# Transformer block on eight cores: TensorE transposes in the norm stage, another order of tiles and weight loads, GpSimd's squares one step later, four quantised token tiles in the norm stage, four in attention and eight in feed forward

### What does this kernel compute?

```python
xn = layernorm(x)                                  # x: 4 x 4096 x 1024
q  = xn @ Wq.T                                     # 8 heads of 256
kv = xn @ Wkv_down.T                               # rank 64
k, v = kv @ Wk_up.T, kv @ Wv_up.T
attn = softmax(q k^T / 16) v @ Wo.T
def fp4(x):                                        # blocks of 16 along the last dim
    scale = max(max|block| / 6, 1e-12)
    return grid[searchsorted(mid, |block|/scale)] * sign * scale
h   = silu(fp4(xn) @ fp4(w_gate).T) * (fp4(xn) @ fp4(w_up).T)   # w: 2816 x 1024
out = x + attn + fp4(h) @ fp4(w_down).T
```

### What was edited?

In the norm stage GpSimd writes the normalised tile instead of ScalarE; TensorE transposes it against an identity into PSUM, and ScalarE copies it from there to xnT. Wq, Wkv and Wku are loaded as plain float32 by the sync queue and converted to bf16 by GpSimd, where before GpSimd's own queue loaded them with a cast; Wvu and Wo still go that way, but their wait now stands at their first use. Tiles come in order, own tokens first, and the queries are spread over chunks 1 to 7. The norms' matmuls are packed, so that two maxima per chunk replace one for each result. Four token tiles (not eight) are quantised in the norm stage, four (not eight) under attention, eight in feed forward, one behind each of the first eight tiles. Under attention GpSimd's square of unit k waits until `from_grid(k - 1)` is over, when VectorE begins the maxima of unit k + 1; before it began as soon as unit k was divided. The first gate matmul waits for the gate and up units only, the down units are waited for one tile later.

```diff
+X_NOW = [2, 6, 10, 14]
+X_ATT = [0, 1, 3, 4]
+X_FFN = [5, 7, 8, 9, 11, 12, 13, 15]
+UNITS = [("x", t, 0, D) for t in X_NOW]
+UNITS += [("x", t, 0, D) for t in X_ATT]
+UNITS += [("g", i, 0, D) for i in range(22)] + [("u", i, 0, D) for i in range(22)]
+UNITS += [("d", i, c0, cl) for i in range(8) for c0, cl in HGR]
+for _t in range(16):
+    UNITS += [("h", _t, c0, cl) for c0, cl in HGR]
+    if _t < len(X_FFN):
+        UNITS.append(("x", X_FFN[_t], 0, D))
...
         def _(e):                                  # gpsimd, norm stage
-            for j in range(4):
-                e.dma_start(out=Wq_b[:, 4 * j:4 * j + 4, :], in_=Wq_view[:, 4 * j:4 * j + 4, :]).then_inc(d_wqj[j], 16)
+            for p in range(16):
+                e.wait_ge(s_rs, p + 1)
+                for a in range(2):
+                    t = 2 * p + a
+                    if t >= 4:
+                        e.wait_ge(s_tr, t - 3)
+                    e.tensor_scalar(out=xnb[t % 4][:, :], in0=xr[p % 3][:, a, :], scalar1=rstd[:, t:t + 1],
+                                    scalar2=nmr[:, t:t + 1], op0=ALU.mult, op1=ALU.add).then_inc(s_apply, 1)
+                if p in (2, 4, 6, 8):
+                    ...
+                    for c in range(4):
+                        op = e.tensor_copy(out=Wq_b[:, c, :], in_=Wq_f[j % 2][:, c, :])
+                    op.then_inc(s_wc, 1)
...
+            def square(k):                         # gpsimd, under attention
+                cl = UNITS[k][3]
+                e.wait_ge(s_w, k + 1)
+                e.wait_ge(s_qo, k)
+                e.tensor_tensor(out=Mb[k % 2][:, 0:cl], in0=win[k % 3][:, 0:cl], in1=win[k % 3][:, 0:cl],
+                                op=ALU.mult).then_inc(s_mp, 1)
-                    if k >= 2:
-                        e.wait_ge(s_qo, k - 1)
...
+            def transposes(p):                     # tensor
+                for t in (2 * p, 2 * p + 1):
+                    e.wait_ge(s_apply, t + 1)
+                    if t >= 2:
+                        e.wait_ge(s_trev, t - 1)
+                    for c in range(KC):
+                        mm = e.transpose(psT[:, (t % 2) * 1024 + c * 128:(t % 2) * 1024 + (c + 1) * 128],
+                                         xnb[t % 4][:, c * 128:(c + 1) * 128], ident[:, :])
+                    mm.then_inc(s_tr, 1)
...
+            for p in range(16):
+                transposes(p)
+                if p >= 2 and p % 2 == 0:
+                    chunk((p - 2) // 2)
+            chunk(7)
...
+            def evict_t(p):                        # scalar
+                for t in (2 * p, 2 * p + 1):
+                    e.wait_ge(s_tr, t + 1)
+                    e.activation(out=xnT[:, :, t * 128:(t + 1) * 128],
+                                 in_=psT[:, (t % 2) * 1024:(t % 2 + 1) * 1024].rearrange("p (c n) -> p c n", c=KC),
+                                 func=AF.Identity).then_inc(s_trev, 1)
...
+            for k in range(KF, NU):                # vector, feed forward
+                kind, t, g0, _ = UNITS[k]
+                if kind == "h":
+                    ...
+                else:
+                    load_normal(k)
+                to_grid(k)
+                if k > KF:
+                    from_grid(k - 1)
```

More of the change, by code:

```diff
@@ L33, with att_units, loads_before, queries_after @@
 VO_AT = [3, 4, 5, 6]
[L36 to L48, removed]
+X_NOW = [2, 6, 10, 14]
+X_ATT = [0, 1, 3, 4]
+X_FFN = [5, 7, 8, 9, 11, 12, 13, 15]
+UNITS = [("x", t, 0, D) for t in X_NOW]
+KA = len(UNITS)
+UNITS += [("x", t, 0, D) for t in X_ATT]
+UNITS += [("g", i, 0, D) for i in range(22)] + [("u", i, 0, D) for i in range(22)]
+K_GU = len(UNITS)
+UNITS += [("d", i, c0, cl) for i in range(8) for c0, cl in HGR]
+KF = len(UNITS)
+for _t in range(16):
+    UNITS += [("h", _t, c0, cl) for c0, cl in HGR]
+    if _t < len(X_FFN):
+        UNITS.append(("x", X_FFN[_t], 0, D))
+NU = len(UNITS)
+UNIT_OF = {u[:3]: k for k, u in enumerate(UNITS)}
+def att_units(it):
+    n = KF - KA
+    return range(KA + n * it // 16, KA + n * (it + 1) // 16)
+def loads_before(k):
+    return sum(1 for m in range(k % 3, k, 3) if m >= KA and UNITS[m][0] != "h")
+def queries_after(ci):
+    return [(j, ci - 1 - j) for j in range(4) if 0 <= ci - 1 - j < 4]
 def event(it):
@@ L136, in build_program @@
[L136 to L139, removed]
+    st = [at(f"st{i}", [128, 2, 2, 6], F32, R4 + 26624 + 96 * i) for i in range(2)]
+    mv = at("mv", [128, 32, 2], F32, R4 + 26816)
+    sd = at("sd", [128, 32], F32, R4 + 27072)
+    km = at("km", [128, 8], F32, R4 + 27200)
+    qm = at("qm", [128, 8], F32, R4 + 27232)
+    kmx = at("kmx", [128, 1], F32, R4 + 27264)
@@ L146, in build_program @@
[L146 to L153, removed]
+    xqT = [at(f"xqT{i}", [128, KC, 128], BF16, R4 + 30720 - 2048 * i) for i in range(2)]
@@ new lines, in build_program @@
+    const = at("const", [128, 168], F32, R4 + 30720)
+    ident = at("ident", [128, 128], BF16, R4 + 31392)
+    sel = at("sel", [128, 32], BF16, R4 + 31648)
+    selk = at("selk", [128, 128], BF16, R4 + 31712)
+    ones = at("ones", [128, 128], F32, R4 + 31968)
+    R5 = R4 + 32768
+    eps = at("eps", [128, 1], F32, R5)
+    negB = at("negB", [128, 8], F32, R5 + 32)
+    rstd = at("rstd", [128, 32], F32, R5 + 64)
+    nmr = at("nmr", [128, 32], F32, R5 + 192)
+    bm = at("bm", [128, 64], F32, R5 + 320)
@@ L183, in build_program, with unit_rows, out_of, mains @@
     WoT_view = WoT.rearrange("(c p) d -> p c d", p=128)
[L186 to L193, removed]
+    def unit_rows(k):
+        kind, i, c0, cl = UNITS[k]
         src = {"x": x_tok, "g": Wg, "u": Wu, "d": Wd}[kind]
         return src[i * 128:(i + 1) * 128, c0:c0 + cl]
-    def units_by(it):
-        return (NU * (it + 1)) // 16
+    def out_of(k):
+        if k < KF:
+            return wqo[k % 2], d_qo[k % 2], 16 * (k // 2)
+        return hqo[(k - KF) % 3], d_ho[(k - KF) % 3], 16 * ((k - KF) // 3)
+    def mains(ci):
+        first = sum(1 + len(queries_after(c)) for c in range(ci))
+        return range(first, first + 1 + len(queries_after(ci)))
+    N_MAIN = 8 + 16
     with nc.Block() as blk:
@@ L204, in _ @@
         def _(e):
[L205 to L227, removed]
+            def load_x(p):
                 if p >= 3:
                     e.wait_ge(s_apply, 2 * (p - 2))
[L230 to L253, removed]
@@ L254, in _ @@
-            for w, u in enumerate(units):
-                kind, i, c0, cl = u
-                if kind == "x":
[L257 to L266, removed]
+                    e.wait_ge(s_xin, sum(1 for t in X_NOW if t < 2 * (p - 2)))
@@ new lines, in load_x, with load_wq, load, put @@
+                e.dma_start(out=xr[p % 3][:, :, :], in_=xr_view[:, p, :, :]).then_inc(d_x[p % 3], 16)
+            def load_wq(j):
+                if j >= 2:
+                    e.wait_ge(s_wc, j + 1)
+                e.dma_start(out=Wq_f[j % 2][:, :, :], in_=Wq_view[:, 4 * j:4 * j + 4, :]).then_inc(d_wqj[j % 2], 16)
+            def load(k):
+                e.wait_ge(s_qo, k - 2)
+                e.dma_start(out=win[k % 3][:, 0:UNITS[k][3]], in_=unit_rows(k)).then_inc(d_win[k % 3], 16)
+            def put(k):
+                kind, i, c0, cl = UNITS[k]
+                e.wait_ge(s_qo, k + 1)
+                buf, done, _ = out_of(k)
+                if kind == "x":
+                    e.dma_start(out=xq_scr[i * 128:(i + 1) * 128, :], in_=buf[:, :]).then_inc(done, 16)
+                    return
+                if kind == "g":
+                    dst = WgT[:, :, i * 128:(i + 1) * 128]
+                elif kind == "u":
+                    dst = WuT[:, :, i * 128:(i + 1) * 128]
+                elif kind == "d":
@@ L277, in _ @@
[L277 to L281, removed]
-            e.wait_ge(s_av, 256)
[L283 to L287, removed]
-                    e.dma_start(out=hqT[t % 2][:, c0 // 128:(c0 + cl) // 128, :], in_=hqo[g][:, 0:cl],
-                                transpose=True).then_inc(d_ht[t % 2][g], 16)
-                if t + 2 < 16:
+                    dst = hqT[i % 2][:, c0 // 128:(c0 + cl) // 128, :]
@@ new lines, in put, with lat_transpose, load_xqT @@
+                e.dma_start(out=dst, in_=buf[:, 0:cl], transpose=True).then_inc(done, 16)
+            def lat_transpose(c):
+                e.wait_ge(s_mainev, mains(c)[0] + 1)
+                e.dma_start(out=latN[:, c * 512:(c + 1) * 512].rearrange("p (k m) -> p k m", m=128)[:, :, 64:128],
+                            in_=latT2[0:64, c * 512:(c + 1) * 512], transpose=True).then_inc(d_latn[c], 16)
+            def load_xqT(t):
+                _, done, before = out_of(UNIT_OF[("x", t, 0)])
+                e.wait_ge(done, before + 16)
+                e.dma_start(out=xqT[t % 2][:, :, :], in_=xq_scr[t * 128:(t + 1) * 128, :], transpose=True).then_inc(d_xqT[t % 2], 16)
@@ new lines, in _ @@
+            e.dma_start(out=const[:], in_=constD).then_inc(d_const, 16)
+            load_x(0)
```

(197 more changed lines are left out.)

357 lines of the change are left out of this document (122 added, 235 removed).

### Where does the old version spend its time?

One profiled execution on the slowest core, in us unless ns is written; L12 is line 12 of the kernel. 1 busy time (PEld: TensorE's weight loads), 2 busy tenths in 40 slices (PEclk: granted clock), 3 DMA queues, 4 the chain that ended last, 5 costly groups with the idle time before them and its releaser, 6 DMA issues.

```text
span 1432.0 us, 18196 instructions; the slowest of 8 cores (1421.5 to 1432.0 us)
## 1 busy us (share of the span) xinstructions
PE 993.8 (69%) x5764; PEld 411.6 (29%) x5818; DVE 1148.9 (80%) x1259; ACT 701.9 (49%) x772; POOL 307.4 (21%) x239
## 2 busy tenths in 40 slices
PE   0013286745767556775567576489999999999993
PEld 0001032212222112221122222144444444444441
DVE  5377727899999999999999999588778888688872
ACT  2134457957969668895679887121122211222210
POOL 2000012234344443443444434400000000000000
PEclk9966698978989889898889898799999999999997
DMA  9977529123333333333333333212222322223321
GB/s 182 179 188 179 143 57 195 68 74 96 94 92 96 89 96 96 97 96 80 92 101 91 86 98 97 63 49 65 65 58 58 85 79 58 65 58 70 72 72 43
DMA packets 204765, 133.26 MB, mean 93 GB/s; under 512 B 179584, under 2 KB 179584, under 8 KB 204672
## 3 DMA queue, kind: packets, MB, share of 16 engines
q1 hardware_dynamic: 187088, 101.74, 28.8%
q0 software_dynamic: 17584, 30.35, 9.3%
HBM read 86.58 MB, written 12.71 MB: 69 GB/s over the span
## 4 chain that ended last, share of the span: by engine, by line
DVE 38%; PE 34%; issue 16%; DMA 4%; SPq 3%; ACT 3%; DVEq 1%; ACTq 0%; POOL 0%; POOLq 0%
DVE win L720 14%; PE psC L553 10%; PE psS L534 9%; PE psS L537 9%; DVE bm L700 7%; DVE win L718 6%; DVE rcp L706 3%; SPq L212 3%; DMA xr<-x_tok 2%; PE psC L547 2%; PE psS L441 2%; DVE st L783 1%; DVE scl L703 1%; DMA Wvu_b<-Wvu 1%; ACT P L662 1%
## 5 line engine op out<-in xcount | busy, mean ns | idle before, releaser
L662 ACT ACTIVATE P<-psS,negB 128x1024 bf16<-128x1024 f32 x512 | 518.1, 1158 | 154.2 <-PE psS L477 153.9
L503 PE MATMUL psC<-P,latN 128*64 128x512 bf16 x2048 | 287.9, 402 | 225.1 <-DVE sraw L838 139.9
L360 POOL TENSOR_TENSOR Mb<-win 128x1024 bf16<-128x1024 f32 (+1 forms) x76 | 196.5, 2585 | 373.4 <-DVE win L708 373.4
L681 ACT ACTIVATE gs<-psS 128x512 f32<-128x512 f32 x96 | 54.0, 562 | 367.5 <-PE psS L537 332.0
L503 PEld LDWEIGHTS psC<-P,latN 128*64 128x64 bf16 x2048 | 116.9, 113 | 397.5 <-issue 360.9
L720 DVE SCALAR_TENSOR_TENSOR win<-Mb,win 128x1024 f32<-128x1024 bf16 (+1 forms) x84 | 210.1, 2501 | 8.7
L534 PE MATMUL psS<-WgT,xqT 128*128 128x512 bf16 (+1 forms) x754 | 167.9, 363 | 22.4 <-DMA xqT<-xq_scr 18.2
L537 PE MATMUL psS<-WuT,xqT 128*128 128x512 bf16 (+1 forms) x752 | 166.9, 362 | 0.8
L475 PE MATMUL psS<-qT,latT 64*128 64x512 bf16 x512 | 158.6, 390 | 11.2 <-ACT P L662 7.4
L477 PE MATMUL psS<-qT,latT 64*128 64x512 bf16 x512 | 162.0, 398 | 0.0
L553 PE MATMUL psC<-WdT,hqT 128*128 128x512 bf16 x689 | 153.7, 379 | 0.8
(11 more groups left out here) (79 smaller groups left out, 853.2 us busy)
## 6 DMA issues: line engine op xcount, KB each, us to landing
xr<-x_tok SPq DMA_DIRECT2D x16, 1024.0 KB, 7.0
win<-Wg SPq DMA_DIRECT2D x22, 512.0 KB, 3.8
win<-Wu SPq DMA_DIRECT2D x22, 512.0 KB, 3.9
win<-Wd SPq DMA_DIRECT2D x16, 512.0 KB, 3.8
xo<-x_tok POOLq DMA_DIRECT2D x16, 512.0 KB, 3.5
o_out<-xo POOLq DMA_DIRECT2D x16, 512.0 KB, 4.8
Wq_b<-Wq POOLq DMA_DIRECT2D x4, 1024.0 KB, 42.4
xq_scr<-wqo SPq DMA_DIRECT2D x16, 256.0 KB, 2.5
```

What stands on the lines that cost most here:

```text
L360: e.tensor_tensor(out=Mb[k % 2][:, 0:cl], in0=win[k % 3][:, 0:cl], in1=win[k % 3][:, 0:cl], op=ALU.mult).then_inc(s_m, 1)
L503: mm = e.matmul(psC[a * 64:(a + 1) * 64, n * 512:(n + 1) * 512], latN[:, w0:w0 + 64], P[(2 * g + a) % 4][:, c * 512:(c + 1) * 512], start= ...
L662: e.activation(out=P[(2 * g + a) % 4][:, :], in_=psS[ev % 3][:, :], func=AF.Exp, bias=negB[:, h:h + 1], scale=SCALE).then_inc(s_exp, 1)
```

### What were the times without the change?

| | us |
|---|---|
| median of the runs | 1432.94 |
| profiled execution, its own time | 1433.53 |
| span of its slowest core in the trace (cores 1421.5 to 1432.0) | 1432.0 |
| first score matmul (end of the norm stage) | 225.03 |
| first gate matmul (start of feed forward) | 917.7 |
| busy over the span: TensorE / VectorE / ScalarE / GpSimd | 993.8 / 1148.9 / 701.9 / 307.4 |

### Faster or slower?

New time over old: 0.9405, so faster.

The changed kernel took 1346.8 us against 1432.72 us in the same series; the ratio is 0.9405 (95% interval 0.9387 to 0.9424), so it is faster by 86 us. The prediction was 1290 us with a range up to 1345.

What follows compares the result with a forecast made beforehand. It took DMA transposes and full DMA engines to limit the norm stage, VectorE attention, and TensorE feed forward until VectorE passes it in eight tiles. 1433 - 65 (norm stage) - 98 (attention) + 20 (feed forward) = 1290 us, range 1240 to 1345.

Steps and rivals of the forecast that it cites:

- Attention, predicted 98 us shorter: Attention: VectorE sets its 693 us; shorter units, 72 instead of 76, bring it to 595 us, a gain of 98.
- a collision with GpSimd: Attention: GpSimd's square beside one VectorE pass costs some 1.45 us per unit, 2.67 against 1.22 us.
- gave back 0.5 us per unit: Attention: allowance of 0.5 us because the moved square may run into the division behind the maxima.
- the 7.75 predicted: Attention: a unit of about 8.7 us on VectorE becomes 7.75; 72 units with evictions make about 585 us.
- The floor of 36 us an iteration: Attention: TensorE's and ScalarE's own chain, 2.0 us per step, 36 per iteration, gives some 575 us.
- Norm stage, predicted 65 us shorter: Norm stage: with 32 DMA transposes and the casting Wq load off the DMA engines, 225 us become about 160.
- a loop through four engines: Norm stage: GpSimd's added normalisations and weight conversions, over 83 us, stand in this loop; no separate cost was given.
- The price predicted for GpSimd: Norm stage: 32 normalisations and weight conversions at 2.6 us, GpSimd's time for a 128x1024 square, are over 83 us.
- Feed forward, predicted 20 us longer: Feed forward: in eight tiles VectorE's work and gaps pass TensorE's pace of about 30 us per tile, losing 20 us.
- 8 us of unit: Feed forward: VectorE's 22.6 us and its gaps grow by about 8 us in each of eight tiles.
- The strongest way to the other side: Whole kernel: square blocks division, GpSimd's loop takes norm gain, feed forward loses 66 us, attention saves 35: 1464 us; slower given 0.02.
- the bad case: Whole kernel: the strongest way to the other side, 1464 us, in which GpSimd's loop takes the norm stage's gain.

### Why the prediction missed: right mechanisms, a norm stage estimated without its chain

The measured 86 us is the sum of two gains and a loss: attention 86 us shorter, the norm stage 36, feed forward 34 longer. The main cause is that GpSimd's square no longer stands beside one of VectorE's passes: with the square's old start put back alone, the kernel took 1409.3 us instead of 1347.5, so that one wait is worth 62 us. (The experiments use copies in place of the remaining DMA transposes; the changed kernel takes 1346.8 us with the transposes and 1347.5 with the copies.)

**Attention, predicted 98 us shorter, measured 86: right, and for the reason given.** The prediction read the 1.45 us between two like passes (2.67 and 1.22 us) as a collision with GpSimd and gave back 0.5 us per unit, in case the square ran into the division behind the maxima. After, the pass took 1.23 us, and the square delayed an operation on 64 columns, the scale, from 0.20 to 0.71 us on average. The amount given back was right by luck: the division was not delayed at all (1.23 us), the small operation ahead of it was. In an ordinary unit it cost 0.66 us, so a unit went from 8.72 to 7.95 us (from the start of one unit's maxima to the next's) and not to the 7.75 predicted; 0.2 us on 72 units are 14 us, about the 12 that were missed. (The floor of 36 us an iteration that the prediction gave TensorE and ScalarE does not follow from its 2.0 us a step: 16 steps are 32.) The four units that left attention are worth about 28 us: putting eight more there cost it 56 us. The old start cost attention 56 us; 56 and 28 make 84 of the 86 us measured. Both were taken singly from the changed kernel: no run put both back, and none moved the square alone in the kernel before.

The Trainium skill, page "SBUF — State Buffer", section "SBUF: two separate sides", says that VectorE and GpSimd share a pair of ports which is an exclusive lock, taken by a VectorE operation with two SBUF inputs or in a two-port mode, and that the loser blocks for the whole instruction. This case agrees: the pass of two tensors that came while the square ran took 2.67 us where its like took 1.22, the maxima of one tensor stayed at 1.20 us beside the square, and the small scale operation ended 0.06 us behind the square's end.

**Norm stage, predicted 65 us shorter, measured 36: this step failed.** The prediction was right that the transposes on the DMA engines held TensorE (74.8 us idle). It named a loop through four engines and went on to "I estimate about 160 us", without a price for that loop and without following the chain that would be left. Two things stood in it. First, the order of in-order engines: VectorE's scale waits for ScalarE's root and for a unit's square, both of which stand behind a chunk's evictions, GpSimd's tile waits for the scale, and TensorE's transposes for the tile. With the root left out and those waits reordered the kernel took 1332.6 us, 15 less than the 1347.5 of its base line, although the new order let a unit's passes collide with GpSimd's tiles (2.0 us instead of 1.23). The price of the order showed the other way as well: with the root only pulled ahead of the chunk, the kernel became 25 us slower with the same work; the ring closed elsewhere, and TensorE's norms waited 61.6 us for ScalarE. Second, TensorE and ScalarE work in turn on every result, 3.1 us for 1.85 us of matmuls, because the norm of a result stands ahead of the next result's matmuls and waits for ScalarE's square. The change itself brought this: before, the norm stood one result later, and a result came every 2.14 us. The chain of the kernel with the order opened goes 16 times over such a turn, an estimate of 15 us, which the prediction put at nothing; no run moved the norms back. Two more couplings taken out (the maxima of all but the last chunk left out, and the Wq conversion one pair later) moved the first score matmul from 179.1 to 170.0 us and the kernel by 3 us only, since the last latents' transfer landed at 177.1. That the turns of TensorE and ScalarE bound what is left from 85 us on, behind the arrival of x (to 31 us) and VectorE (to 84 us), is what the chain shows; no run took these apart. The price predicted for GpSimd, 2.6 us for a tile, was an upper bound: the tile took 1.21 us.

What made the 36 us that were gained is not shown either: no run put back the transposes, the casting Wq load or the four quantised tiles by themselves. By the trace, some 3.2 of them were not in the prediction: before, TensorE stood idle for that long ahead of the first score matmul, waiting for the load of Wvu, and the change moved that wait to the weight's first use.

**Feed forward, predicted 20 us longer, measured 34: the cause was right, the size was not.** VectorE does pass TensorE in the tiles that carry a token unit, and with the units moved back under attention feed forward took 514.2 us, as before the change. The prediction counted 22.6 us of VectorE's work in a tile and 8 us of unit, with some gaps. The work was nearly right, 30.8 us per tile; with gaps the tile with a unit takes 33.63 us against 30.24, 3.4 us more where the prediction had 2.5 (20 us over eight tiles). From the first finished tile to the eighth 22 us are lost so. The term that the prediction put at nothing is the start: the first finished tile comes 81.6 us behind the first gate matmul instead of 70.3, with two token units ahead of it on VectorE, which is the other 11. The move pays all the same: the kernel with the units under attention was 25 us slower.

**The strongest way to the other side**, that the square would block the division as long as it had blocked the pass and that GpSimd's loop would take the norm stage's gain, did not come: the division took 1.23 us throughout. But the part on the loop named half of what made the norm stage fall short, and a price for it stood in the bad case only. Of the 57 us between 1290 and 1346.8, by stages about 29 are the norm stage's, 14 feed forward's and 12 attention's.

### What carries over to other kernels?

Where two like passes of VectorE differ in time, look which GpSimd operation runs beside the long one, and move that operation beside one that it does not hold, here the maxima: one wait was worth 62 of 1409 us. When a bound is removed from a stage with several in-order engines, write down which engine waits for which behind what before naming a new time: here the next bound was the ring, pulling one operation forward closed it at a worse place, and a small matmul that waits for another engine, placed ahead of independent work, cost about 1 us each time by the two traces. Work moved into a stage costs only what passes the engine that bounds it, but count the moved engine's gaps and the start of the stage too: a unit cost 3.9 us in feed forward and 7.1 under attention.

### What did the runs show of the hardware that was not expected?

- GpSimd suffers from the collision as VectorE does: the same 128x1024 square took 2.63 us beside passes of two tensors and 1.88 us beside the maxima, and a 128x512 product with two inputs 2.0 us before and 1.16 after.
- A float32 operation of VectorE on 64 columns with one input, 0.20 us alone, waits for the end of GpSimd's square like an operation with two tensors (0.86 us in the unit shown), while maxima over 1024 columns of one tensor do not (1.20 us).
- In the norm stage of the changed kernel eight matmuls of 128x512 took 1.89 us at 70 and at 92 us, but 3.47 us at 64 and 3.62 us at 87 us. The granted clock, as a share of 2.4 GHz, was 0.54 from 60 to 68 us and 0.58 from 87 to 92 us, near the lower of its two levels (1.2 GHz), and 1.00 from 92 to 100 us. TensorE had stood idle 12 us and 8 us for GpSimd's tile shortly before the two slow groups.
